# Narrow attentions joined into one pass of head pairs, with a separate bank for the last group of values

## The diff under test

The first pass no longer reads `ks`: it multiplies the first bf16 parts alone, from the evictions of q and k, each head in its own 32 rows (`qz`), two heads a unit. It is `lead` pairs of heads ahead of the second pass (four in layer 0, two in layers 1 and 3). Maxima are split in two parts by GpSimd, a pair of heads at a time, turned into two rows of the bank that also holds the pair's slots, and copied out with them. Values follow the second pass by two pairs. The last group of values has its own bank, and the first three groups are turned back and normalised before the fourth is. Part of layer 0's mask additions moves from TensorE to VectorE, and more of layer 3's. GpSimd splits q; weights' columns are put in head order on the chip; the DMA of the layer-3 weights is issued ahead of the layer-1 keys' transfers; the startup loads are reordered and their signal divided; layer 1's key and value projections come after layer 0's attention; two runs of keep-warm matmuls ahead of norms go; and the gates of the last two top-2 blocks take exponentials on GpSimd by `pow`.

```diff
 class NarrowKV(Stage):
-        pe.wait_ge(*c.attn_w_in[self.layer].at(16))
+        pe.wait_ge(*c.w_turned.at(c.wk_turned[self.layer]))
...
     def load(self, sp, heads, signal):
+        to, of = (w.rearrange("r (g i) t -> r g i t", i=GROUP) for w in (c.ks[:, :, :], c.kd))
         for block in range(PARTS):
-            sp.dma_start(c.ks[block * PART_ROWS:block * PART_ROWS + PART_ROWS, heads, :], c.kd[:, heads, :]).then_inc(signal.sem, 16)
+            sp.dma_start(to[block * PART_ROWS:block * PART_ROWS + PART_ROWS, :, heads, :], of[:, :, heads, :]).then_inc(signal.sem, 16)
 class NarrowAttention(Stage):
-    LAG = 6
+    def __init__(self, core, layer, norm, kv, lead=2):
...
     def on_dve(self, i):
-        return self.biased and i % 2 != 0
+        return self.biased and (i % 2 != 0 or i % 8 == 6) or self.masked and i >= 4 * self.lead and i % 4 != 0
...
+    def gpsimd(self, pool):
+        for b in range(HP):
+            pool.wait_ge(*s["maxed"].at(4 * b + 4))
+            m, parts = c.mx[:, :, 2 * b:2 * b + 2], c.mparts[:, :, 2 * b:2 * b + 2, :]
+            high = parts[:, :, :, 0:1].rearrange("p q n o -> p q (n o)")
+            pool.tensor_copy(high, m).then_inc(s["m_high"].sem, 1)
+            pool.wait_ge(*s["m_high"].at(b + 1))
+            pool.tensor_tensor(parts[:, :, :, 1:2].rearrange("p q n o -> p q (n o)"), m, high, ALU.subtract).then_inc(s["m_ready"].sem, 1)
+    def leading(self, pe, u):
+        b, q = divmod(u, QC)
+        wait(pe, s["maxed"], 2 * u - 2)
+        for k in range(2):
+            j, i = (2 * b + k) % GROUP, (2 * b + k) // GROUP
+            r = slice(PART_ROWS * j, PART_ROWS * j + PART_ROWS)
+            ins = pe.matmul(c.ps[2 * (u % 2) + k][:, :], c.qz[r, i, q * P:q * P + P], self.k16[r, :], start=True, stop=True)
+        ins.then_inc(s["s1"].sem, 1)
+    def value_bank(self, g):
+        return self.core.ps[2 if g == GROUPS - 1 else 6]
+    def tensor(self, pe, project_values=None):
+        keep_warm(c, pe, c.ps[0], 3)
+        self.leading(pe, 0)
+        self.leading(pe, 1)
...
+        for u in range(4, 2 * lead):
+            keep_warm(c, pe, c.ps[6], 3)
+            self.leading(pe, u)
+        self.before_scores(pe)
+        self.pair_scores(pe, 0)
+        self.slots(pe, 1)
+        for b in range(HP):
+            more = b + lead < HP
+            if more:
+                self.leading(pe, 2 * (b + lead))
+            self.values_at(pe, b, 0)
+            if b + 1 < HP:
+                self.shifts(pe, b + 1)
+            self.scores(pe, 2 * b + 1, 0)
+            self.scores(pe, 2 * b + 1, 1)
+            if more:
+                self.leading(pe, 2 * (b + lead) + 1)
+            self.values_at(pe, b, 1)
+            if b + 2 < HP:
+                self.slots(pe, b + 2)
+            if b + 1 < HP:
+                self.pair_scores(pe, b + 1)
+        pe.wait_ge(*s["maxed"].at(2 * HEADS))
+        self.turn_back(pe, 0)
+        self.turn_back(pe, 1)
+        self.values(pe, GROUPS - 1, 0)
+        self.values(pe, GROUPS - 1, 1)
+        self.turn_back(pe, 2)
+        self.values(pe, GROUPS - 1, 2)
+        self.values(pe, GROUPS - 1, 3)
+        self.turn_back(pe, GROUPS - 1)
...
     def vector_out(self, dve):
+        normalise(slice(0, GROUPS - 1), 0)
+        normalise(slice(GROUPS - 1, GROUPS), QC)
 class Gate(Stage):
+    def gpsimd(self, pool):
+        pool.tensor_tensor(self.pr[:, :, :], self.core.euler[:, :].rearrange("p (t e) -> p t e", t=QC), self.lg[:, :, :], ALU.pow
+                           ).then_inc(s["exped"].sem, 1)
 # build
-        at0 = NarrowAttention(c, 0, n0, kv0)
+        at0 = NarrowAttention(c, 0, n0, kv0, lead=4)
...
+                sp.wait_ge(*at0.s["added"].at(QC))
+                load(c.attn_w[3][:, :, :], "attn_w3", c.attn_w_in[3])
                 kv1.sync_out(sp)
                 kv1.sync_in(sp)
                 kv1.sync_rest(sp)
-                sp.wait_ge(*at0.s["added"].at(QC))
-                load(c.attn_w[3][:, :, :], "attn_w3", c.attn_w_in[3])
...
-                kv0.tensor_v(pe)
+                at0.tensor(pe, kv0.tensor_v)
                 kv1.tensor(pe)
                 kv1.tensor_v(pe)
-                at0.tensor(pe)
-                n1.tensor(pe, (c.ps[7], 9))
+                n1.tensor(pe)
...
-                n2.tensor(pe, (c.ps[7], 9))
+                n2.tensor(pe)
```

More of the change, by code:

```diff
@@ L1 @@
+import struct
 from contextlib import ExitStack
@@ L207, in tensor_v @@
         if self.layer == 0:
[L208 to L211, removed]
+            pe.wait_ge(*c.attn_vo_in.at(16))
         for k in range(KC):
             ins = pe.matmul(self.banks[1][:, k * P:k * P + P], c.ctxT[:, k * P:k * P + P], self.w[:, 2, :],
-                            start=(self.layer != 0), stop=True, skip_group_check=True)
+                            start=True, stop=True, skip_group_check=True)
         ins.then_inc(s["v_mm"].sem, 1)
@@ L318, in project_scalar @@
         if self.layer == 0:
[L319 to L324, removed]
+            bias = c.bqk[:, 0:1]
+        act.activation(c.qparts[:, 0, :], c.ps[6][:, 0:S], ACT.Identity, bias=bias, scale=DH ** -0.5).then_inc(s["q_p0"].sem, 1)
@@ L341, in project_vector, with project_gpsimd @@
[L341 to L345, removed]
+        dve.wait_ge(*c.own_done.at(1))
+        self.head_rows(dve, 0).then_inc(s["qz"].sem, 1)
+    def project_gpsimd(self, pool):
+        c, s = self.core, self.s
+        chain = Chain(pool, s["ch"])
+        pool.wait_ge(*s["q_p0"].at(2))
+        chain(pool.tensor_tensor(c.qrest[:, :], c.qfull[:, :], c.qparts[:, 0, :], ALU.subtract))
+        chain(pool.tensor_copy(c.qparts[:, 1, :], c.qrest[:, :]))
+        pool.tensor_tensor(c.qparts[:, 2, :], c.qrest[:, :], c.qparts[:, 1, :], ALU.subtract).then_inc(s["q_split"].sem, 1)
@@ L377, in tensor, with shifts @@
[L377 to L380, removed]
+                pe.matmul(c.ps[7][PART_ROWS * n:PART_ROWS * n + PART_ROWS, k * S:k * S + S], c.pick[:, head_at(2 * b + k), :],
+                          c.qparts[:, n, :], start=True, stop=True, skip_group_check=True)
+    def shifts(self, pe, b):
+        c, s = self.core, self.s
+        pe.wait_ge(*s["m_ready"].at(b + 1))
+        for k in range(2):
+            for q in range(QC):
+                at = k * S + q * P
+                ins = pe.matmul(c.ps[7][SHIFT_ROW:SHIFT_ROW + SHIFT_PARTS, at:at + P], c.mparts[:, q, 2 * b + k, :], c.identb[:, :],
+                                start=True, stop=True, skip_group_check=True)
+        ins.then_inc(s["m_tr"].sem, 1)
@@ new lines, in leading @@
+    def leading(self, pe, u):
+        c, s = self.core, self.s
+        b, q = divmod(u, QC)
+        wait(pe, s["maxed"], 2 * u - 2)
+        for k in range(2):
+            j, i = (2 * b + k) % GROUP, (2 * b + k) // GROUP
+            if q == 0 and k == 0:
+                pe.wait_ge(*s["qz"].at(i + 1))
+            r = slice(PART_ROWS * j, PART_ROWS * j + PART_ROWS)
+            ins = pe.matmul(c.ps[2 * (u % 2) + k][:, :], c.qz[r, i, q * P:q * P + P], self.k16[r, :], start=True, stop=True)
+        ins.then_inc(s["s1"].sem, 1)
@@ new lines, in scores @@
+    def scores(self, pe, n, hf):
+        c, s = self.core, self.s
+        i, h, bank, R = 2 * n + hf, head_at(n), c.ps[4 + hf], self.rows
+        if i >= 2 and self.on_dve(i - 2):
+            wait(pe, s["biased"], self.dve_blocks(i - 1))
+        else:
+            wait(pe, s["exped"], i - 1)
+        for k in range(2):
+            kc, o = 2 * hf + k, bank[:, k * S:k * S + S]
+            extra = [c.mcol[:, kc, :]] if self.masked and not self.on_dve(i) else \
+                [c.fcol[:, m, kc, :] for m in range(3)] if self.biased and not self.on_dve(i) else []
+            for m, e in enumerate(extra):
+                pe.matmul(o, c.identb[:, :], e, start=(m == 0), stop=False)
+            ins = pe.matmul(o, c.ks[0:R, h, kc * P:kc * P + P], c.qs[0:R, n, :], start=not extra, stop=True)
+        ins.then_inc(s["s2"].sem, 1)
@@ new lines, in value_bank, with values @@
+    def value_bank(self, g):
+        return self.core.ps[2 if g == GROUPS - 1 else 6]
+    def values(self, pe, g, kc):
+        c, s = self.core, self.s
+        if kc == 0:
+            pe.wait_ge(*s["exped"].at(8 * g + 7))
+            if g < GROUPS - 1:
+                wait(pe, s["u_cp"], g)
+        if kc == KC // 2:
+            pe.wait_ge(*s["exped"].at(8 * g + 8))
+        for i in range(GROUP):
+            ins = pe.matmul(self.value_bank(g)[32 * i:32 * i + DH + 1, 0:S], c.vs[self.layer][:, kc, head_at(GROUP * g + i), :],
+                            c.pT[g % 2][:, i, kc, :], start=(kc == 0), stop=(kc == KC - 1), skip_group_check=True)
+        if kc == KC - 1:
+            ins.then_inc(s["pv"].sem, 1)
@@ L381, in tensor, with values_at, before_scores @@
+    def values_at(self, pe, b, second):
+        g, late = divmod(b - 2, 2)
+        if 0 <= g < GROUPS:
+            if g == 0 and late == 0 and not second:
```

(148 more changed lines are left out.)

484 lines of the change are left out of this document (193 added, 291 removed).

## The program it belongs to

```python
# per core: x 256 x 128, context 512 x 128
def narrow(xn, ctx, Wq, Wk, Wv, Wo, extra):        # layers 0, 1, 3
    q, k, v = split16(xn @ Wq), split16(ctx @ Wk), split16(ctx @ Wv)   # layer 0 with biases
    s = einsum('hqd,hkd->hqk', q, k) / sqrt(8)
    s = masked_or_biased(s, extra)    # 0: mask of 256 x 512; 1: mask of 512 keys; 3: + bias of 256 x 512
    return merge(softmax(s) @ v) @ Wo
x = x + narrow(layernorm(x), ctx, ..., mask)       # layer 0
x = x + ffn0(layernorm(x))                         # experts choose tokens
x = x + narrow(layernorm(x), ctx, ..., key_mask)   # layer 1
x = x + ffn1(layernorm(x))                         # top 2 of 8 experts
x = x + wide(layernorm(x), ctx)                    # layer 2
x = x + ffn2(layernorm(x))                         # top 2 of 8 experts
x = x + narrow(layernorm(x), ctx, ..., bias)       # layer 3
x = x + ffn3(layernorm(x))                         # adapters
```

## Where the time went without the edit

| what | value |
|---|---|
| time, median of 3 | 407.41 us (407.16 to 408.36) |
| profiled execution, own time | 409.59 us |
| its span on the slowest core | 407.8 us |
| spans of the eight cores | 399.0 to 407.8 us |
| busy PE / DVE / ACT / POOL | 354.7 / 228.7 / 195.8 / 91.7 us |
| chain that ended last | PE 52%, issue 17%, DVE 15%, ACT 7%, DMA 7% |

### One profiled run, no edit

The page is one execution under the profiler, slowest core; times in us unless marked ns, Lnnn a source line. Parts: engine busy times, 40 slices in busy tenths (PEclk is TensorE's granted clock), DMA queues, the critical chain, the costliest instruction groups (busy, mean ns, idle before and its releaser), DMA issues.

```text
span 407.8 us, 6252 instructions; the slowest of 8 cores (399.0 to 407.8 us)
## 1 busy us (share of the span) xinstructions
PE 354.7 (87%) x2335; PEld 216.4 (53%) x2335; DVE 228.7 (56%) x561; ACT 195.8 (48%) x373; POOL 91.7 (22%) x91
## 2 busy tenths in 40 slices
PE   7629999879878998999997999999749988899884
PEld 2304554325523333889964666666548953555463
DVE  3898840693468822564447464654481137984244
ACT  1336775383136885543354443344244425666441
POOL 7970000020200002950020354454270000000000
PEclk9859999999879999999999799999978999999999
DMA  7599920006790006000074000000410000000000
GB/s 130 156 250 300 346 86 2 0 2 149 208 283 19 2 2 154 3 0 2 0 227 186 0 2 0 2 2 2 157 31 2 2 0 2 1 2 0 2 0 14
DMA packets 8642, 27.78 MB, mean 68 GB/s; under 512 B 1594, under 2 KB 3811, under 8 KB 7940
## 3 DMA queue, kind: packets, MB, share of 16 engines
q1 hardware_dynamic: 8034, 26.01, 22.4%
q10 hardware_dynamic: 578, 1.37, 1.1%
HBM read 25.92 MB, written 1.44 MB: 67 GB/s over the span
## 4 chain that ended last, share of the span: by engine, by line
PE 52%; issue 17%; DVE 15%; ACT 7%; DMA 7%; SPq 1%; POOL 1%; POOLq 0%; DVEq 0%; ACTq 0%
PE ps L726 10%; PE ps L1108 7%; PE ps L741 6%; PE ps L1140 4%; PE ps L410 3%; PE ps L463 3%; DVE mx L543 3%; PE ps L441 2%; DMA rows<-in_rows 2%; DMA attn_w<-in_attn_w 2%; PE ps L1086 2%; PE ps L976 2%; DVE junk L540 1%; PE ps L440 1%; PE ps L97 1%
## 5 line engine op out<-in xcount | busy, mean ns | idle before, releaser
L726 PE MATMUL ps<-xnT,weights_a 128*128 128x256 f32 x192 | 46.3, 393 | 8.1 <-ACT pbuf L764 5.4
L514 ACT ACTIVATE pbuf<-ps 128x512 f32<-128x512 f32 x80 | 44.3, 595 | 16.9 <-PE ps L441 16.2
L164 POOL TENSOR_TENSOR norm_st<-norm_st,half 128x2 f32<-128x2 f32 x8 | 5.6, 696 | 198.1 <-DVE norm_st L154 198.1
L410 PE MATMUL ps<-ks,qs 128*128 128x512 bf16 x96 | 34.8, 409 | 12.7 <-issue 7.1
L726 PEld LDWEIGHTS ps<-xnT,weights_a 128*128 128x128 f32 x192 | 36.3, 196 | 13.4 <-issue 7.1
L441 PE MATMUL ps<-qs,ks 128*128 128x256 bf16 x192 | 37.9, 273 | 0.6 <-ACT pbuf L514 0.5
L1186 ACT ACTIVATE pbuf<-ps 128x512 f32<-128x512 f32 x32 | 19.1, 597 | 37.7 <-PE ps L1108 37.7
L97 PE MATMUL ps<-identb 128*128 128x512 bf16 (+1 forms) x120 | 32.1, 397 | 2.4 <-POOL identb L1594 2.3
L1108 PE MATMUL ps<-weights_b,ks 128*128 128x256 f32 (+1 forms) x128 | 32.5, 399 | 0.0
L1223 DVE TENSOR_REDUCE mx<-ps 128x1 f32<-128x512 f32 x32 | 20.6, 685 | 15.7 <-PE ps L1086 15.4
L463 PE MATMUL ps<-pbuf,vs 128*9 128x256 f32 x384 | 28.7, 381 | 0.0
(11 more groups left out here) (252 smaller groups left out, 638.5 us busy)
## 6 DMA issues: line engine op xcount, KB each, us to landing
weights_a<-in_ffn_w SPq DMA_DIRECT2D x8, 512.0 KB, 12.3
weights_a<-in_ffn_w SPq DMA_DIRECT2D x2, 2048.0 KB, 12.9
ks<-k_slots SPq DMA_DIRECT2D x9, 384.0 KB, 6.9
wide<-in_wide_w SPq DMA_DIRECT2D x1, 2048.0 KB, 23.2
weights_b<-in_ffn_w SPq DMA_DIRECT2D x4, 512.0 KB, 25.5
weights_a<-in_ffn_w1a SPq DMA_DIRECT2D x4, 512.0 KB, 8.3
weights_a<-in_ffn_w1b SPq DMA_DIRECT2D x4, 512.0 KB, 9.9
k_slots<-kparts SPq DMA_DIRECT2D x9, 128.0 KB, 3.3
```

The costliest lines, as they stand in the source:

```text
L410: pe.matmul(A[q][:, :], c.qs[:, j, q * P:q * P + P], c.ks[:, j, :], start=True, stop=True).then_inc(s["s1"].sem, 1)
L514: act.activation(c.pT[g % 2][:, h % GROUP, 2 * hf:2 * hf + 2, :], scores, ACT.Exp).then_inc(s["exped"].sem, 1)
L726: ins = pe.matmul(c.ps[i % 4][:, g * S:g * S + S], w[:, e, f * P:f * P + P], c.xnT[:, :], start=True, stop=True)
```

## Timing with the edit

Run time went down by 8.7%.

The changed kernel takes 372.03 us (median of 4, 371.86 to 373.03) against 407.88 us: the ratio is 0.9126, 95% interval 0.9094 to 0.9158.

The account below looks back on a forecast made before the run. Layer 0's first pass was held behind the keys' DRAM trip and issue, and its second pass by a six-head lag. Gains of 9.5 + 10 + 2.5 + 2 = 24 us gave 384 us, range 374 to 396.

Parts of the forecast that it names:

- the freed first pass: Layer 0's attention: the first pass needs only evicted q and k, not the keys' DRAM trip; 9.5 us gained after stalls.
- The pass of eight pairs: Layer 0's second pass: a mean pair takes 3.4 us, so eight pairs starting near 30 us end near 57.
- the start of the second pass: Layer 0: near 30 us, after a first pass starting near 15 us, with the keys back by then.
- eight units with masks, key splits and value eviction: Layer 0's first pass on VectorE: eight units of two 0.69 us maxima, 11 us, with the other work sharing the engine.
- the 4.74 us ahead of the first pass: Layer 0 before the change: counted as issue, beside the keys' 4.76 us DRAM trip, before a start at 28.77 us.
- Layers 1 and 3: Their attentions: lose the six-head lag, separate value stages and half of ScalarE's and VectorE's idle ends; 5 us each.
- the lag: Layers 1 and 3: the second pass's six-head distance behind the first goes; part of 5 us each, not sized alone.
- no start to win: Layers 1 and 3: no gain from an earlier start, as their keys are back already.
- two table loads: Top-2 blocks' gates: exponentials on GpSimd spare these loads; 2 us gained.
- The weights' transfer and fewer keep-warm matmuls: Layer-3 weights' transfer, 8.89 us on the chain, moves ahead; with fewer keep-warm matmuls, 2.5 us gained.
- The feared loss: Three attentions: each pair's serial steps through one bank cost 6 us instead of 3.4, losing 62 us; 446 at worst; slower 0.08.

## Review

### Why the gain was larger than forecast

**The main cause.** The first exponential of each narrow attention comes sooner, by 16.1 us in layer 0, 10.6 in layer 1 and 6.4 in layer 3 on a core at full clock in the changed kernel, while the pass from the first to the last exponential and the tail behind it nearly keep their lengths (27.6 and 28.1 us before and after in layer 0). In layer 0 the first pass no longer waits for the keys' trip through DRAM; in layers 1 and 3 the second pass follows the first at about half the distance (5.4 us instead of 10.8 in layer 1, from the start of the first pass to the first exponential, on cores at full clock). The three stages give 16.3, 9.1 and 7.4 of the 39.6 us that the median stages give in all. In layer 0 the cause was tried: with the first pass made to wait for the keys from DRAM again, and the rest of the change in place, the kernel took 381.24 us instead of 372.03 and the stage was 11.1 us longer. In layers 1 and 3 the cause is shown in part: a longer lead cost 2.2 and 2.7 us, but the old order was not put back there.

**Layer 0: the direction and mechanism right, the size too small.** The forecast was 9.5 us for the freed first pass; the stage gave 16.3. The pass of eight pairs was put at 27 us and took 28.1, the tail at 5.5 and took 6.2. The step that failed is the start of the second pass, put near 30 us: the first exponential came at 22.9, on core 4. Two terms of it were mis-sized. The first pass was expected to begin at 15 us and began at 11.2. And its eight units with masks, key splits and value eviction were put at 15 us, where the first exponential followed 11.7 us after the first weight load. The masks' conversions, 3.28 and 4.07 us before, are now in halves: 0.42 and 0.64 us for the rows, 0.76 for both halves of the columns. Most of their old time was waiting for GpSimd. The forecast took the 4.74 us ahead of the first pass for issue, as the chain named it; on core 4 they were the second conversion, for which the first pass waits in the program: it ran until 28.10 us beside a fill by GpSimd, and the pass's first weight load came at 28.27. With the fills held back in the kernel before, both conversions took 0.7 us and the first pass started at 23 to 25 us on most cores. Of the 17.1 us by which the first pass starts sooner on core 4, the wait put back in the changed kernel accounts for 10.2 and the fills held back in the kernel before for 5.1. The last 1.8 were not tried. In the kernel before, a subtraction of the key split ahead of the trip took 3.96 us beside a copy by GpSimd; the changed kernel has no such copy there, and the same subtraction takes 0.69.

**Layers 1 and 3: right in kind, too small.** They were put at 5 us each and gave 9.1 and 7.4. The forecast named the lag, and sized its term too low. From the first weight load of the first pass to the first exponential it went, on core 4, from 12.1 to 5.4 us in layer 1 and from 10.4 to 6.0 in layer 3. The forecast also said that they had "no start to win": the first pass started 3.8 and 2.0 us sooner after the norm, since it no longer waits for the slots of q. About 1.9 of layer 1's 9.1 us come with the granted clock, which the forecast did not price: 48.6 us on the one core of the kernel before that kept the full clock there, 50.5 on the median core. With a lead of four pairs instead of two the first exponential came 4.7 us later and the attentions grew by 2.2 and 2.7 us, so about half of a lead's length is recovered, not all. The kernel before could not have had this by its constant: with a lag of five heads instead of six it took 417.23 us instead of 408.23, as TensorE then waits for the shifts of each group of four. A plausible reading is that shifts for each pair are what allows the short lag; the pairs alone were not tried in the old order.

**Gates: the right block, the wrong cause.** The forecast gave 2 us to two table loads that the exponentials on GpSimd spare. Put back on ScalarE, with all else of the change in place, they cost nothing in layer 2's experts (34.43 us both ways) and 0.5 in layer 1's. One line of the change that the forecast did not price is enough for the 6.0 us of layer 2's experts: GpSimd waits for the gate before it splits the layer-3 bias. The same wait, put in the kernel before, took that stage from 40.4 to 34.5 us. There ScalarE's exponential had waited for the gate, and TensorE 5.03 us for the activations behind it, and at the end of that wait its granted clock fell to 0.50; with GpSimd's wait put in, the stage kept the full clock on all eight cores. Whether the exponentials on GpSimd would have done as much without the wait was not tried. The sign was in the trace before: three gate operations on 128 x 128 elements at 1.07 to 2.17 us, which take 0.29 with GpSimd idle.

The Trainium skill, SBUF — State Buffer, section "Who interferes with whom", says that GpSimd and VectorE share one pair of ports as an exclusive lock held for a whole instruction, which casts and tensor_scalar can take, and so can a two-input operation against a GpSimd operation that reads SBUF. By that rule a held operation ends about when GpSimd's does, and the traces agree: a fill that ran from 20.02 to 23.56 us held a conversion begun at 20.82 until 24.10, and a copy of 3.67 us held a two-input subtraction of 0.69 us for 3.96.

**The weights' transfer and fewer keep-warm matmuls: no gain.** They were put at 2.5 us. The stage of layer 0's experts, in which the transfer of 8.89 us lay, went from 32.9 to 33.6 us. In the kernel before TensorE waited for it for only 1.7 us on core 6 and 0.7 on core 4; the length of a transfer in the chain was read as a wait. What takes the 0.7 us was not tried.

**Early normalising: almost nothing.** With all four groups normalised at the end instead of three early, the kernel took 370.82 us, no more than the changed kernel's 372.03, and layers 1 and 3 were each 0.17 us longer. The tail after the last exponential kept its 6 to 7 us. What the separate bank of the last group is worth by itself was not tried.

**The feared loss did not come.** Maxima, GpSimd, turning and slot copy in series for each pair were the way to a slower kernel. On core 4 TensorE waited for GpSimd's parts 0.3 us in layer 0, with four pairs of lead, and 1.2 and 0.7 in layers 1 and 3, with two; with four pairs there too those waits were gone, and the two attentions were longer all the same. GpSimd's cast of a pair's maxima takes 0.21 us.

**Still open.** Of the 1.5 us of layer 1's experts, 0.5 were tried. Three gate operations there took 0.63 to 0.65 us beside GpSimd's casts in the kernel before and 0.29 each in the changed one, about 1 us in all, which would be the rest; that was not tried. The 5.2 us that layer 0 keeps with the first pass behind the trip were not divided further between contention, masks, clock and order, nor was the move of more additions to VectorE tried by itself.

### What to carry to other kernels

In an attention of two passes, look for what the first exponential waits for. Here nothing was recovered of a late start that was an idle wait, and about half of one that was work done ahead. Look for what the first pass waits for, and give the pass that finds the maxima only the data that it can have at once. Before moving work, compare the duration of one VectorE operation with others of its shape; where it is several times as long, look at what GpSimd does in that stretch, and hold it back to a place where VectorE's operations read PSUM. When such a filler is moved, look at what it lands on: held until the last maximum, the fills in the kernel before stalled a cast of eight columns by 3 us.

### What the runs showed of the hardware that was not expected

- VectorE's casts and conversions of data in SBUF beside GpSimd's fills took about the time of the fill, whatever their own: 3.47 us for a cast of 0.29, 3.24 for one of 0.17, 4.07 for a conversion of 0.69. Two-input additions and subtractions beside the same fills did not: 0.42 us at 20.14 and 20.49 us on core 4 of the kernel before. Beside a copy by GpSimd a two-input subtraction of 0.69 us took 3.96.
- Additions with one operand in PSUM did not suffer: beside the fills of 3.51 us in layer 0 of the changed kernel (the first two at 39.69 and 43.26 us on core 4) the mask additions took 0.69 us, as elsewhere.
- GpSimd's power on 128 x 16 elements took 2.90 us, ScalarE's exponential of the same 0.22 plus two table loads of 1.28; in the changed kernel's blocks the choice between them was worth 0.5 us at most.
- A stretch at a granted clock of 0.50, from about 101 to 117 us, fell into layer 1's attention on one core, with TensorE busy for 10.00 of 10 us in the middle of it; that core's stage took 46.8 us where the median core's took 41.5. With the gates' exponentials on ScalarE another core had the same (46.8 us). The trace does not tell why it came there.
- Every core of the kernel before was granted 0.50 for part of the start of layer 0. On core 4 it was so from about 18 to 31 us, during and behind waits of TensorE of 5.2 and 7.0 us. The longest such wait on core 4 of the changed kernel was 2.5 us, and its granted clock was 1.00 throughout.
